# First tiles of two attentions and of the expert and final stages filled by the stage in front

## What was changed

The two attentions' first tiles (queries, keys, values of two heads, bias, null scores) are allocated ahead of the stage in front (`Begin`, `attend_behind`), which pads and fills them. The layer-0 mask of the first batch is turned into a bias in the context stage. The routing stage marks its list with six wide VectorE operations and two GpSimd ones, gathers the experts' first rows and loads the first six weight tiles. The final stage's weights, small inputs and first attention output are loaded in the attention in front of it, and the addition and low part of the later outputs move from GpSimd to VectorE. The gather stage copies and multiplies in another order, and its fourth batch of gathered rows uses the first one's tile. The numbers of zero multiplies change with all this. Three further spaces are opened and closed.

```diff
+class Begin:
+
+
+    def __init__(self, sp, heads, dh, per_query):
+        self.stacked, self.per_query, self.dh, self.heads = 3 * dh <= P, per_query, dh, heads
+        self.qs = [sp.sb(f"qs{i}", [P, S], F32R) for i in range(2)]
+        self.ks = [sp.sb(f"ks{i}", [P, CTX], F32R) for i in range(2)]
+        self.kl = None if self.stacked else [sp.sb(f"kl{i}", [P, CTX], F32R) for i in range(2)]
+        self.v_raw = [sp.sb(f"v_raw{i}", [P, KT, P // 2]) for i in range(2)]
+        self.bias = sp.sb("bias", [P, QT if per_query else 1, CTX], BF16)
+        self.sn = None if per_query else sp.sb("sn", [P, heads, QT])
+        self.qk_loaded = [sp.sem(f"qk_loaded{i}") for i in range(2)]
+        self.v_loaded = [sp.sem(f"v_loaded{i}") for i in range(2)]
+        self.bias_loaded = [sp.sem(f"bias_loaded{t}") for t in range(QT)]
+        self.sn_loaded, self.padded = sp.sem("sn_loaded"), sp.sem("padded")
+
+    def pad(self, pool):
+        for tile in (self.qs + self.ks if self.stacked else self.kl):
+            pool.memset(tile[:].bitcast(F32), 0.0).then_inc(self.padded, 1)
+
+    def load(self, sync, q_s, k_s, v_s):
+        sync.wait_ge(self.padded, 4 if self.stacked else 2)
+        dh = self.dh
+        for i in range(2):
+            rows = slice(i * dh, (i + 1) * dh)
+            for n, part in enumerate((0, 1, 0) if self.stacked else (0, 1)):
+                sync.dma_start(self.qs[i][n * dh:(n + 1) * dh, :].bitcast(F32), q_s[part, 0, rows, :]
+                               ).then_inc(self.qk_loaded[i], 16)
+            for n, part in enumerate((0, 0, 1) if self.stacked else (0, 0)):
+                sync.dma_start(self.ks[i][n * dh:(n + 1) * dh, :].bitcast(F32), k_s[part, 0, rows, :]
+                               ).then_inc(self.qk_loaded[i], 16)
+            if not self.stacked:
+                sync.dma_start(self.kl[i][0:dh, :].bitcast(F32), k_s[1, 0, rows, :]).then_inc(self.qk_loaded[i], 16)
+            sync.dma_start(self.v_raw[i][:], v_s[0, :, i * P // 2:(i + 1) * P // 2].rearrange("(t p) d -> p t d", p=P)
+                           ).then_inc(self.v_loaded[i], 16)
+
+
+def attend_behind(stage, args, tag, ahead):
+
+    nc, _, heads, dh, q_s, k_s, v_s, o_s, bias_s, null_s, null_kv = LATER[tag]
+    with Space(nc, f"{tag}_begin") as sp:
+        first = Begin(sp, heads, dh, null_kv is None)
+        stage(first, *LATER[args])
+        attend(*LATER[tag], ahead, first)
...
                         load_rows(u)
+            first.pad(pool)
...
+                    sync.dma_start(m0_raw[:], mask0[0].rearrange("(t p) k -> p t k", p=P)).then_inc(m0_loaded, 16)
+                if b == B - 1:
+                    for half in range(2):
+                        sync.wait_ge(k_stored[half], 32)
+                        sync.wait_ge(v_stored[half], 16)
+                    sync.wait_ge(q_stored, 32)
+                    first.load(sync, q0s, k0s, v0s)
...
+                if b == B - 2:
+                    dve.wait_ge(m0_loaded, 16)
+                    for tile in range(QT):
+                        dve.tensor_scalar(first.bias[:, tile, :], m0_raw[:, tile, :], 0.0, BIG, ALU.is_equal, ALU.mult
+                                          ).then_inc(first.bias_loaded[tile], 16)
...
+            for t in range(0, KT, 2):
+                pool.memset(vz[0][:, t:t + 2].bitcast(F32), 0.0).then_inc(made, 1)
+            pool.wait_ge(made, 3 + KT // 2)
+            split_v(0, 0)
+            if per_query:
+                for n in range(QT, QT + 2):
+                    load_mask(n)
+            for t in range(0, KT, 2):
+                pool.memset(vz[1][:, t:t + 2].bitcast(F32), 0.0).then_inc(made, 1)
...
+                    if b or j >= 2:
+                        load_qk(b, j)
+                    if j == 0 and b:
                         for t in range(QT if per_query else 1):
                             load_bias(b, t)
                         if null:
                             cols.wait(sync, (b * chunks - 1) * COLS + 1)
                             apart(sync, spare)
                             sync.dma_start(sn[:], null_s[b]).then_inc(sn_loaded, 16)
-                    if j % group == 0:
+                    if j % group == 0 and (b or j >= 2 * group):
...
-            pe.wait_ge(made, 3)
...
-            busy(pe, o_ps[:], 28 if null else 40)
+            busy(pe, o_ps[:], 3)
             for tile in range(6):
                 if tile >= 2:
                     busy(pe, o_ps[:], 4)
                 scores(0, tile)
+            pe.wait_ge(made, 3)
...
+    ring = LATER["ring"] = ExitStack()
+    raw = LATER["raw"] = [ring.enter_context(nc.sbuf_tensor(f"raw{i}", [P, HID], F32)) for i in range(RING)]
+    LATER["first_rows"] = ring.enter_context(nc.sbuf_tensor("first_rows", [P, TS, D], F32))
+    LATER["raw_loaded"] = [nc.alloc_semaphore(f"raw_loaded{i}") for i in range(RING)]
+    LATER["first_loaded"], LATER["w1"], LATER["w2"] = nc.alloc_semaphore("first_loaded"), w1, w2
...
-        attend(*LATER["a0"], ahead)
+        attend_behind(context, "c", "a0", ahead)
...
+            for k in range(TOP):
+                at = at_high[:, k * NB:(k + 1) * NB, :]
+                pool.wait_ge(split_at, k + 1)
+                pool.tensor_tensor(at, at.bitcast(F32), token[:].unsqueeze(2).broadcast_to([P, NB, SB]), ALU.mult
+                                   ).then_inc(token_at, 1)
+            pool.wait_ge(stored, 16 * (2 * B + 1))
+            pool.wait_ge(list_made, 1)
+            for i in range(TS):
+                pool.indirect_dma_start(LATER["first_rows"][:, i, :], None, xns,
+                                        bass.IndirectOffsetOnAxis(ap=list_i[:, i:i + 1], axis=0)
+                                        ).then_inc(LATER["first_loaded"], 16)
...
+            e0 = sync.value_load(tile_i[0:1, 0:1], min_val=0, max_val=E - 1)
+            for q in range(RING):
+                src = LATER["w1"][e0, q * P:(q + 1) * P, :] if q < KC else LATER["w2"][e0, (q - KC) * P:(q - KC + 1) * P, :]
+                sync.dma_start(LATER["raw"][q][:], src).then_inc(LATER["raw_loaded"][q], 16)
...
-            busy(pe, bank[0][:].rearrange("p a n -> p (a n)"), 36)
+            busy(pe, bank[0][:].rearrange("p a n -> p (a n)"), 42)
             for n in range(TOP * NB):
-                if n % 4 == 0:
-                    pe.wait_ge(marked, n // 4 + 1)
+                if n % NB == 0:
+                    pe.wait_ge(token_at, n // NB + 1)
+                if n % 8 == 0:
...
-            for n in range(TOP * NB):
-                k, t = n // NB, n % NB
-                dve.tensor_scalar(at_low[:, n, :], iota_p[:], low_f[:, k, t:t + 1], None, ALU.is_equal)
-                ins = dve.tensor_scalar(at_high[:, n, :], iota_b[:], high_f[:, k, t:t + 1], token[:, t:t + 1],
-                                        ALU.is_equal, ALU.mult)
-                if n % 4 == 3:
-                    ins.then_inc(marked, 1)
+            for k in range(TOP):
+                dve.tensor_tensor(at_high[:, k * NB:(k + 1) * NB, :], iota_b[:].unsqueeze(1).broadcast_to([P, NB, SB]),
+                                  high_f[:, k, :].unsqueeze(2).broadcast_to([P, NB, SB]), ALU.is_equal
+                                  ).then_inc(split_at, 1)
+            flat_low = low_f[:].rearrange("p k t -> p (k t)")
+            for n in range(0, TOP * NB, 8):
+                dve.tensor_tensor(at_low[:, n:n + 8, :], iota_p[:].unsqueeze(1).broadcast_to([P, 8, P]),
+                                  flat_low[:, n:n + 8].unsqueeze(2).broadcast_to([P, 8, P]), ALU.is_equal
+                                  ).then_inc(marked, 1)
...
-            gather(0)
...
-            for q in range(CH):
+            for q in range(RING, CH):
...
-            busy(pe, first_bank, 24)
+            busy(pe, first_bank, 4)
...
+                if b == B - 1:
+                    pool.wait_ge(x2_ready, 1)
...
+                    sync.dma_start(first.bias[:, 0, :], LATER["bias1"][0:1, :].broadcast_to([P, CTX])
+                                   ).then_inc(first.bias_loaded[0], 16)
+                    sync.wait_ge(sn_stored, 16)
+                    sync.dma_start(first.sn[:], null_s[0]).then_inc(first.sn_loaded, 16)
+                    sync.wait_ge(stored, 32)
+                    for i in range(2):
+                        sync.wait_ge(v_stored[i], 16)
+                    first.load(sync, q1s, LATER["k1s"], v1s)
...
-            values(3)
+            values(3, range(QT - 1))
             turn(1)
+            values(3, range(QT - 1, QT))
...
+            copy_values(0, range(2))
...
+        attend_behind(gather, "g", "a1", ahead)
+        finish_rows(nc, x2s, o1s, out, pieces, w_raw, g_raw, gamma_row, be_sb, bg_raw, ot0, ot20, w_loaded, loaded,
+                    o_begun)
...
-            add(1)
             for b in range(B):
-                if b + 1 < B:
-                    low(b + 1)
-                total_of(b, 0)
-                if b + 2 < B:
-                    add(b + 2)
```

(69 more changed lines are left out.)

195 lines of the change are left out of this document (85 added, 110 removed).

## The computation

```python
x = x + tanh(g_xattn[0]) * L0_xattn(layernorm(x), ctx, ctx, mask)     # 16 heads of 16, mask per query
x = x + tanh(g_ffn[0])   * L0_ffn(layernorm(x))                       # 8 experts, top 2, three layers 256-1024-1024-256
x = x + tanh(g_xattn[1]) * L1_xattn(layernorm(x), ctx, mask1)         # 8 heads of 64, a null key and value, norm at the end
x = x + tanh(g_ffn[1])   * L1_ffn(layernorm(x))                       # 8 experts of 256x256, top 1, weight = its softmax

# inside L0_xattn
scores = einsum('bhqd,bhkd->bhqk', query, key) * scale
scores = where(mask == 0, -inf, scores)
out = einsum('bhqk,bhkd->bhqd', softmax(scores), value)
# inside L0_ffn
topk_idx = top_k(einsum('bnd,ed->bne', x, expert_tokens), 2)
for i in range(8):
    w = mean(topk_idx == i, axis=-1)
    outputs += expert_mlp(x, W1[i], b1[i], W2[i], b2[i], W3[i], b3[i]) * w
```

## Baseline

| | |
|---|---|
| time, median of 3 | 2397.16 us (2396.99 to 2408.34) |
| profiled execution, its own time | 2399.04 us |
| span of that execution | 2397.3 us |
| mean granted TensorE clock | 0.966 |
| TensorE matmul busy | 2220.5 us (93%), 13920 instructions |
| VectorE busy | 1805.2 us (75%) |
| ScalarE busy | 1565.5 us (65%) |
| GpSimd busy | 468.3 us (20%) |

### One profiled run, no edit

How to read it: one execution, slowest core, us unless ns; L and a number is a source line. 1 busy time by engine, 2 the same in 40 slices (tenths; PEclk the granted TensorE clock), 3 DMA queues, 4 the chain that set the end, 5 groups by cost and what they waited for, 6 DMA issues and landing times. The chain is left out here.

```text
span 2397.3 us, 42950 instructions
## 1 busy us (share of the span) xinstructions
PE 2220.5 (93%) x13920; PEld 1913.9 (80%) x13920; DVE 1805.2 (75%) x3313; ACT 1565.5 (65%) x2815; POOL 468.3 (20%) x519
## 2 busy tenths in 40 slices
PE   8799999999998979999999999988889999996898
PEld 7688787787786759999999999986768777775676
DVE  6799999999997667767777777644448888884565
ACT  3399899898995316666666666643348888883343
POOL 1330120300001001100110010105023234333343
PEclk9899999999999979999999999998889999998898
DMA  7621222212124846656657757727554555545100
GB/s 279 213 79 35 71 73 57 70 40 66 44 61 138 281 155 241 238 196 243 246 188 248 250 186 243 245 84 236 212 158 122 137 128 140 126 100 186 58 18 18
DMA packets 228314, 354.30 MB, mean 148 GB/s; under 512 B 79095, under 2 KB 137100, under 8 KB 228158
## 3 DMA queue, kind: packets, MB, share of 16 engines
q1 hardware_dynamic: 211246, 310.97, 40.6%
q0 software_dynamic: 9232, 28.83, 3.7%
q10 hardware_dynamic: 7680, 12.59, 2.1%
HBM read 271.34 MB, written 76.62 MB: 145 GB/s over the span
## 5 line engine op out<-in xcount | busy, mean ns | idle before, releaser
L1030 DVE TENSOR_TENSOR a_pt_lo<-a_t,a_pt_hi 128x512 fp32r<-128x512 f32 x768 | 500.0, 685 | 65.5 <-ACT a_pt_hi L924 62.2
L924 ACT ACTIVATE a_pt_hi<-a_t 128x512 fp32r<-128x512 f32 x768 | 430.5, 598 | 99.0 <-PE a_t L841 49.5
L917 ACT ACTIVATE a_p<-a_s,a_nmax 128x1024 f32<-128x1024 f32 x384 | 429.2, 1118 | 43.3 <-DVE a_nmax L1022 33.5
L841 PE MATMUL a_t<-a_ident,a_p 128*128 128x128 f32 x3072 | 423.0, 276 | 16.7 <-DVE a_pt_lo L1030 15.9
L841 PEld LDWEIGHTS a_t<-a_ident,a_p 128*128 128x128 f32 x3072 | 354.1, 140 | 99.8 <-DVE a_pt_lo L1030 17.8
L1993 DVE TENSOR_TENSOR e_w_lo<-e_raw,e_w_hi 128x1024 fp32r<-128x1024 f32 x276 | 325.3, 1227 | 35.4 <-ACT e_w_hi L1888 34.5
L854 PE MATMUL a_o<-a_pt_hi,a_vz 128*128 128x512 f32 x768 | 336.9, 439 | 10.5 <-issue 8.9
L1022 DVE CUSTOM_DVE_ANT_0 a_s<-a_s,a_bias 128x1024 f32<-128x1024 f32 x256 | 313.2, 1224 | 4.6 <-PE a_s L830 3.4
L855 PE MATMUL a_o<-a_pt_lo,a_vz 128*128 128x512 f32 x768 | 302.1, 393 | 0.0
L1888 ACT ACTIVATE e_w_hi<-e_raw 128x1024 fp32r<-128x1024 f32 x276 | 276.2, 1085 | 27.1 <-DMA e_raw<-in_L_ffn_W_dram 13.6
L1778 PE MATMUL e_l<-e_h_hi,e_w_hi 128*128 128x256 f32 x1024 | 287.1, 280 | 0.0
(11 more groups left out here) (414 smaller groups left out, 4352.2 us busy)
## 6 DMA issues: line engine op xcount, KB each, us to landing
e_raw<-in_L_ffn_W_dram SPq DMA_DIRECT2D x276, 512.0 KB, 5.7
a_ks<-k1s SPq DMA_DIRECT2D x64, 256.0 KB, 4.0
a_ks<-k0s SPq DMA_DIRECT2D x192, 64.0 KB, 2.2
k1s<-r_k_hi SPq DMA_DIRECT2D x8, 1024.0 KB, 4.3
k1s<-r_k_lo SPq DMA_DIRECT2D x8, 1024.0 KB, 7.9
v1s<-g_v_st SPq DMA_DIRECT2D x8, 1024.0 KB, 5.7
a_qs<-q1s SPq DMA_DIRECT2D x64, 128.0 KB, 2.6
a_kl<-k1s SPq DMA_DIRECT2D x32, 256.0 KB, 4.6
```

Of the source, the lines that this page charges most:

```text
L841: ins = pe.transpose(t_ps[t % 2][:, u * P:(u + 1) * P], p[j % NP][:, u, t * P:(t + 1) * P], ident[:])
L917: act.activation(p[j % NP][:, t, :], s_ps[t % 2][:], ACT.Exp, bias=nmax[:, jb, t:t + 1], scale=-1.0, accum_out=sums[:, jb, t:t + 1]).then_ ...
L924: act.activation(pt_hi[t % NB4][:], t_ps[t % 2][:], ACT.Copy).then_inc(hi_moved.sem, 1)
L1030: dve.tensor_tensor(pt_lo[t % NB4][:], t_ps[t % 2][:], pt_hi[t % NB4][:].bitcast(F32), ALU.subtract).then_inc(lo_moved.sem, 1)
```

## On the chip

Run time went down by 2.3%.

The changed kernel takes 2343.52 us (median of 4, 2339.96 to 2347.02) against 2397.07 us for the kernel before (median of 4): a ratio of 0.9771, 95% interval 0.9749 to 0.9792, 53.6 us less. The prediction was 2359 us with 2347 to 2373 as its range, so the kernel got faster by 15 us more than forecast. The profiled execution has a span of 2339.1 us, at a mean clock of 0.970 (0.966 before).

What follows compares the result with a forecast made beforehand. The prediction took what ends last at each barrier between the seven stages to set the time. Savings of 46 us less 3 us for barriers and 5 us for cold starts gave net 38 us: 2359 us, range 2347 to 2373.

Steps and rivals of the forecast that it cites:

- 46 us of savings: Whole kernel: first scores 14 and 7.5 us, list and experts' start 13, final stage 8.8, gather stage 3.
- 8 us of costs: Whole kernel: 3 us for three further barriers and semaphore clears, 5 us for TensorE's cold starts at four seams.
- First scores of the attentions: Attention starts: first scores about 1.5 us behind the opening, saving 14 us in the first attention, 7.5 in the second.
- List and experts' start: Routing's end: six wide operations take about half of 13 us, the remaining 14.8 shrink to about 8; 13 us together.
- Loading rows and weights in front: Experts' start: with rows and first weights already in flight, the remaining 14.8 us shrink to about 8.
- Gather stage: Gather stage: early copies answer a single wait of up to 3.1 us, of 5.1 in all; counted as 3 us.
- Final stage: Final stage's start: 32 of 44 zero multiplies go, 8.8 us, if its weights and first output have landed.
- the additions' move from GpSimd to VectorE: Final stage: VectorE takes GpSimd's share of the additions; taken as hidden, with no cost counted.
- The 3 us for three further barriers: Further barriers: three more, with semaphore clears, cost an estimated 3 us.
- The 5 us for colder starts: Four seams: TensorE starts cold on real work, an estimated 1 to 1.5 us each, so 5 us.
- The strongest rival: Stages in front held up, half clock stays through first heads and first expert layer: 55 us lost, 2414 us; slower 0.01.

## Looking back

### Why the prediction was right in direction and too small in size

The forecast was 38 us less, from 46 us of savings and 8 us of costs. Measured were 53.6 us. The direction held, and so did the mechanism of the shorter starts; the sum was made of terms that were wrong both ways.

**The main cause of the outcome** is three groups of waits of TensorE taken away, each a third of the whole or less: the final stage's start and loop (17.6 us in the profiled executions), the gather stage's order (12 to 18 us), and the stage seams at the two attentions, the list and the experts (16 us together). About 6 to 7 us more come from the placing of tiles in the expert stage.

**First scores of the attentions, forecast 14 and 7.5 us, measured 4.5 and 3.5.** That the zero multiplies and the padding would go, and scores would follow the opening by about 1.5 us, was right (2.1 and 2.2 us). The sum itself was a little low, as 16.3 us from opening to first scores less 1.5 are 14.8. The failed step is that the sum put the hold-up of the stage in front at nothing, and named it only as a rival. The context stage's last product came 4.5 us later: 2.5 us of mask work stand in VectorE's queue there, TensorE waited 2.7 us for a low part and then ran at 1.2 GHz, with a granted clock of 0.82 from 79 to 84 us against 1.00 at the same place before. Then 14 load issues, 7 us of SyncE's time, stood ahead of the last query stores. Issuing them a batch earlier brought the first scores from 101.5 to 96.4 us. At the second attention the opening came 4 us later behind the last store than before. There the store was issued right behind its data as before, but SyncE waited 7.0 us for its landing instead of 3.5. The loads had been issued some 10 us earlier, and the DMA engines moved 410 GB/s with a busy share of 1.05 from 1713 to 1717 us, against 271 GB/s and 0.78 at the same place before. That the loads are the reason was not tried by itself.

**List and experts' start, forecast 13 us, measured 8.4** (4.0 to the list's end, 4.4 behind it; 6.9 as a mean over the traced kernels). The mistake is to have priced the list by VectorE alone. Its wide operations took 8.2 us instead of 13.1, and the 32 products on TensorE then ended 3.1 us behind it. All of the saving is in the high marks, whose product with the tokens went to GpSimd, and that move had a price: the two wide low marks that ran beside GpSimd's products took 2.28 us each and the two behind them 1.21 us, so that the first products on TensorE waited longer. The Trainium skill, in "VectorE: DVE Perf Modes", section "Mode 2×_2P — use both read ports for one tensor", says that an operation on one tensor and a constant in SBUF can be done at two results in a cycle and one on two tensors can't. No run here shows that factor: the narrow marks, which were of the first kind, took 0.20 us for 128 columns, and the wide ones, of the second kind, 0.15 us where GpSimd did not work beside them. Loading rows and weights in front was worth 3.7 us, not 7: with the loads put back into the expert stage, the time from the list to the first transposes grew from 9.7 to 13.4 us. The step left out is again the hold-up in front: with the gathers ahead of the barrier the expert stage opened 7.8 us behind the last list product instead of 5.9.

**Gather stage, forecast 3 us, measured 17.9 in the profiled execution and about 12 as a mean** (119.4 us over five kernels with the new order, 131.9 over three with the old one). This is the largest term that was too small. The prediction read one row, TensorE's wait for copies, and took its longest piece. The same view also listed 6.6 us for low parts of queries and 4.0 us for low parts of rows, and the reordering answers to all. With the whole order put back the kernel took 2364.0 us, 17 to 20 us more; with the order alone on the kernel before 2387.7, 11 us less. Which part of it carries the gain was not settled: the first two copies put back gave a stage of 119.3 us, VectorE's order put back 119.9 us, both among the 115.8 to 121.6 us of the full order, so neither is needed alone for most of it.

**Final stage, forecast 8.8 us, measured 17.6.** The 8.8 us were the zero multiplies, and the first product did come 8.2 us earlier after the opening. Two steps failed. The first is that the sum stopped at the first product. The chain of the kernel before ran through the load of the last expert weights, 13.56 us from issue to landing, and then ScalarE's split of them, before the first norm could go on. With the weights loaded a stage earlier the first gate product came 13.2 us earlier after the opening. The second is that the additions' move from GpSimd to VectorE was taken as hidden. With all else changed and the additions back on GpSimd, the loop took 165.6 us instead of 155.9, and TensorE waited 9.8 us instead of 0.6 for VectorE's reading of banks. In that kernel the stage was only 8.0 us shorter than before (191.5 against 199.5), so the other half of the stage's gain is the move. The traces show what the additions did on GpSimd: where one of VectorE's operations on two operands began beside them, it did not end before they did. A product of four columns took 3.13 us instead of 0.16 beside an addition of 4.61 us, and in the kernel before an update of x took 4.76 us instead of 0.48. On VectorE an addition itself takes 2.28 us, less than half of its time on GpSimd.

**Expert stage, forecast nothing, measured 10.9 us in the profiled execution and about 7 us as a mean** (698.3 us over seven kernels with the new tile order, 705.0 over two with the old one). Its loop is unchanged. Early loads don't explain it (701.0 us without them). Moving the tile of gathered rows alone behind the ring tiles, so that the tiles of split weights and biases lie 2 KB further on, brought the kernel before to 2395.1 us, a ratio of 0.998 (0.9966 to 0.9994), and its expert stage to 700.6 us. Over the same 5,500 products TensorE was busy for 681.9 us there, against 688.5 and 687.5 with the tile in its old place and 679.6 to 684.2 in the seven kernels made from the changed one. That the place is a part of the cause is shown by this; why it matters was not found.

**Costs, forecast 8 us.** The 3 us for three further barriers came from no row. Two of the barriers stand where they can be seen: behind the second attention, where its last transposes to the final stage's first zero multiply took 17.1 us with and without one, and at the end, 10.9 us behind the last expert product instead of 10.5. The 5 us for colder starts were too much as well. TensorE did start at the lower clock (0.73 and 0.67 granted in the first 6 us of the two attentions' scores, against 1.00 before), but the first scores to the first transposes took only 0.4 and 0.7 us longer, and the experts' first transposes to their first product 0.5 us. The strongest rival, held-up stages and a lasting half clock worth 55 us, was right in kind, as the hold-ups came to 9.6 us at the first attention, about 4 at the second and 1.9 at the experts, and wrong in size, as the clock's mean rose from 0.966 to 0.970.

By means over all traced kernels that have the change in question the terms are 4.3 (first scores) + 6.9 (list and experts' start) + 6.7 (experts) + 12.5 (gather) + 2.1 (second attention with its start) + 17.3 (final) = 50 us of the 53.6 us measured. That the forecast of 38 us came within a third of this is in part luck: 13.5 us too much at the attentions and 4.6 us at the list stood against savings that were put too small elsewhere.

### What to carry to other kernels

Zero multiplies or other filler in a trace are an upper bound of what a start can give only up to the first real product; follow the chain of waits on to where the stage runs steadily, as the slowest load often stands there. Work moved in front of a barrier goes into some queue: ask what stands behind it there, above all the stores that the barrier waits for, and put it where the queue has slack. Before a piece of work is left on GpSimd because it is idle, look in the trace whether VectorE's operations beside it take longer than elsewhere. For a reordering, sum all waits of the bounding engine in that stage, and not only the one that the most visible line answers to.

### What the runs showed of the hardware

- VectorE's operations on two operands were held up by GpSimd's additions and products. Marks of 128 x 1024 took 2.28 us beside a GpSimd product of 128 x 640 and 1.21 us behind it; a product of 128 x 4 took 3.13 us beside an addition of 128 x 2048 and 0.16 us without; an update of 128 x 256 took 4.76 and 0.48 us. Each of the last two ended less than 0.3 us behind GpSimd's operation.
- GpSimd's product of 128 x 640 took 1.78 to 2.24 us, where VectorE's comparison of the same size took 0.82 us; an addition of 128 x 2048 took 4.61 us on GpSimd and 2.28 us on VectorE.
- The same loop of 5,500 products kept TensorE busy 1% less (681.9 instead of 688.5 and 687.5 us) when its split weights and biases lay 2 KB further on in each partition, with no other difference in the code.
- A stage of the same code varies from execution to execution by up to 6 us in 120 (gather) and in 700 (experts), so that a true saving of 5 us at the first attention did not show in the kernel's time.
